# Score and value steps of an attention pair placed in twos, with a new order of all steps

**Profile.** The page is one execution under the profiler, slowest core; times in us unless marked ns, Lnnn a source line. Parts: engine busy times, 40 slices in busy tenths (PEclk is TensorE's granted clock), DMA queues, the critical chain, the costliest instruction groups (busy, mean ns, idle before and its releaser), DMA issues.

```text
span 1306.9 us, 20304 instructions
## 1 busy us (share of the span) xinstructions
PE 1191.7 (91%) x7102; PEld 762.6 (58%) x7102; DVE 807.4 (62%) x1595; ACT 887.9 (68%) x1971; POOL 526.5 (40%) x444
## 2 busy tenths in 40 slices
PE   5799998898988989888999899999999999999965
PEld 4466565465654556645556466665666666665644
DVE  4645747785477845777645865485648664674443
ACT  2577767469665687655976678679777878678711
POOL 2655546964469645596511721031013201221021
PEclk9799999999989999998999999999999999999976
DMA  5222000000000000000000002300000000000000
GB/s 182 77 76 72 21 1 25 1 2 9 2 9 1 1 1 9 9 16 3 1 25 10 25 9 46 69 1 9 9 1 1 9 9 1 1 2 1 9 1 9
DMA packets 37316, 24.80 MB, mean 19 GB/s; under 512 B 18656, under 2 KB 31328, under 8 KB 37216
## 3 DMA queue, kind: packets, MB, share of 16 engines
q1 hardware_dynamic: 36640, 22.45, 6.1%
q10 hardware_dynamic: 576, 1.05, 0.2%
HBM read 17.20 MB, written 6.29 MB: 18 GB/s over the span
## 4 chain that ended last, share of the span: by engine, by line
PE 73%; DVE 12%; issue 5%; ACT 5%; POOL 3%; DMA 1%; SPq 0%; DVEq 0%; POOLq 0%; ACTq 0%
PE pj_bank L984 16%; PE o_bank L1009 15%; PE s_pair L973 14%; PE pj_bank L852 5%; PE pj_bank L1021 5%; PE pj_bank L854 4%; PE pj_bank L853 4%; PE pj_bank L993 2%; PE pj_bank L1055 2%; DVE rot_b L1435 2%; PE pj_bank L1071 2%; DVE negmax L1447 2%; ACT arena L1212 1%; PE pj_bank L1035 1%; PE pj_bank L929 1%
## 5 line engine op out<-in xcount | busy, mean ns | idle before, releaser
L1447 DVE TENSOR_REDUCE negmax<-s_pair 128x2 f32<-128x1024 f32 x256 | 310.6, 1214 | 174.6 <-PE s_pair L973 174.2
L1222 ACT COPY arena<-pj_bank 128x512 f32<-128x512 f32 x512 | 281.4, 594 | 139.2 <-PE pj_bank L984 137.1
L1212 ACT ACTIVATE arena<-s_pair,negmax 128x512 f32<-128x512 f32 x512 | 353.4, 703 | 20.7 <-DVE negmax L1447 20.3
L984 PE MATMUL pj_bank<-ident,arena 128*128 128x128 f32 x2048 | 289.8, 283 | 9.0 <-ACT c_probsT L1258 3.8
L984 PEld LDWEIGHTS pj_bank<-ident,arena 128*128 128x128 f32 x2048 | 229.4, 143 | 92.1 <-issue 52.8
L1009 PE MATMUL o_bank<-arena,v_sb 128*64 128x512 f32 x1024 | 244.4, 607 | 0.0
L784 POOL TENSOR_TENSOR r_in<-recips,ones 128x512 f32<-128x512 f32 x64 | 66.9, 1046 | 411.6 <-DVE recips L1455 371.7
L762 POOL TENSOR_TENSOR rot_b<-rot_b,rope_cs 128x512 f32<-128x512 f32 x96 | 124.7, 1299 | 79.6 <-DVE rot_b L1435 79.6
L973 PE MATMUL s_pair<-k_hi,q_hi 64*128 64x512 f32 x512 | 130.7, 507 | 9.1 <-ACT arena L1212 8.7
L1009 PEld LDWEIGHTS o_bank<-arena,v_sb 128*64 128x64 f32 x1024 | 65.2, 137 | 115.3 <-issue 96.3
L1212 ACT ACTIVATION_READ_ACCUMULATOR arena<-s_pair,negmax 128x1 f32 x512 | 110.0, 215 | 0.0
(11 more groups left out here) (172 smaller groups left out, 1828.3 us busy)
## 6 DMA issues: line engine op xcount, KB each, us to landing
stage<-w SPq DMA_DIRECT2D x11, 256.0 KB, 2.9
vw_s<-x_new SPq DMA_DIRECT2D x8, 256.0 KB, 2.6
vw<-vw_s SPq DMA_DIRECT2D x32, 64.0 KB, 2.2
arena<-w ACTq DMA_DIRECT2D x4, 256.0 KB, 5.0
x_sb<-x SPq DMA_DIRECT2D x4, 256.0 KB, 3.5
cqT<-w SPq DMA_DIRECT2D x2, 512.0 KB, 8.6
wo<-w SPq DMA_DIRECT2D x2, 512.0 KB, 7.4
kw_s<-h_hi SPq DMA_DIRECT2D x4, 256.0 KB, 2.4
```

Source lines behind the costliest of these rows:

```text
L984: ins = pe.transpose(pj("t", g, i)[:, t * P:(t + 1) * P], probs[:, g % 2, t, head, kt * P:(kt + 1) * P], ident[:, :])
L1212: act.activation(probs[:, g % 2, t, head, :], scores("sm", g, t)[:, head, :], ACT.Exp, bias=negmax[:, g % 2, t, head:head + 1], accum_out= ...
L1222: act.copy(probsT[:, i // 2, i % 2, :], pj("t", g, i)).then_inc(S["pt_made"], 1)
L1447: dve.tensor_reduce(negmax[:, g % 2, t, :], scores("sm", g, t)[:, :, :], AX_X, ALU.max, negate=True).then_inc(S["max_made"], 1)
```

**Timings so far.**

| | before |
|---|---|
| median of 3 runs | 1305.99 us (1301.68 to 1308.82) |
| the profiled execution | 1308.69 us, span 1306.9 us |
| TensorE (PE) busy | 1191.7 us, 91% |
| ScalarE (ACT) busy | 887.9 us, 68% |
| VectorE (DVE) busy | 807.4 us, 62% |
| GpSimd (POOL) busy | 526.5 us, 40% |
| PE busy from 340 to 500 us (layer 0) | 143.86 of 160 us |
| PE busy from 830 to 985 us (layer 1) | 153.56 of 155 us |

**Reference program.**

```python
def _attn(x, ctx, Wq, Wk, Wv, Wo, bo, heads):      # layer 1; layer 0 also rotates q and k
    q = (x @ Wq).reshape(b, n, heads, -1)
    k = (ctx @ Wk).reshape(b, j, heads, -1)
    v = (ctx @ Wv).reshape(b, j, heads, -1)
    sim = jnp.einsum('bihd,bjhd->bhij', q, k) * scale
    attn = jax.nn.softmax(sim, axis=-1)
    out = jnp.einsum('bhij,bjhd->bihd', attn, v).reshape(b, n, -1)
    return out @ Wo + bo
...
x = _attn(h, h, ...) + x          # 512 x 512 scores per head
x = _attn(h, context, ...) + x    # 512 x 32 scores per head
x = _ff(h, ...) + x
```

**Modification.** In the table, `sm` and `av` now have two times a pair and not four, and each time places two steps right behind one another. All times of the pairs, the units and the steps that run once are new; those of the units and the once-only steps are left out here. No instruction is added or taken away.

```diff
 PAIR_TIMES = {
     True: {                                # layer 0
-        "q": (-10.024,),
...
-        "k": (-9.419,),
...
-        "sm": (5.767, 7.05, 8.349, 10.212),
-        "max": (4.621, 6.113, 7.045, 11.909),
-        "exp": (6.789, 6.838, 8.233, 8.831, 9.42, 12.593, 12.594, 17.798),
...
-        "t": (21.872, 22.797, 23.753, 24.307, 24.345, 25.423, 25.845, 26.416),
-        "tc": (22.216, 23.711, 23.751, 23.918, 24.135, 26.097, 26.263, 26.676),
-        "av": (29.155, 29.319, 29.394, 29.967),
+        "q": (-22.542,),
...
+        "k": (-13.127,),
...
+        "sm": (0.312, 6.512),
+        "max": (5.859, 6.455, 12.181, 14.856),
+        "exp": (2.732, 2.755, 2.76, 2.888, 10.554, 10.834, 12.021, 12.69),
...
+        "t": (18.285, 18.847, 19.601, 20.042, 20.219, 20.337, 22.986, 24.863),
+        "tc": (17.01, 17.445, 17.503, 19.383, 19.523, 19.599, 22.646, 25.908),
+        "av": (23.301, 27.962),
...
     False: {                               # layer 1
-        "sm": (5.049, 7.364, 13.191, 14.074),
...
-        "av": (25.689, 26.112, 31.768, 32.784),
+        "sm": (0.296, 6.63),
...
+        "av": (23.36, 27.825),
...
+TOGETHER = {"sm": 2, "av": 2}
...
         for g in range(UNITS * PAIRS):
             for name, times in PAIR_TIMES[g < B * PAIRS].items():
+                n = TOGETHER.get(name, 1)
                 for i, t in enumerate(times):
-                    add(t + PERIOD * g, name, g, *([i] if len(times) > 1 else []))
+                    for j in range(n):
+                        add(t + PERIOD * g, name, g, *([n * i + j] if n * len(times) > 1 else []))
```

More of the change, by code:

```diff
@@ L92 @@
     True: {
-        "q": (-10.024,),
-        "rot_q": (-11.188,),
-        "hi_q": (-6.894,),
-        "lo_q": (1.163,),
-        "k": (-9.419,),
-        "rot_k": (-10.347,),
-        "hi_k": (-6.261,),
-        "lo_k": (-1.954,),
-        "sm": (5.767, 7.05, 8.349, 10.212),
-        "max": (4.621, 6.113, 7.045, 11.909),
-        "exp": (6.789, 6.838, 8.233, 8.831, 9.42, 12.593, 12.594, 17.798),
[L104 to L107, removed]
@@ L108 @@
-        "t": (21.872, 22.797, 23.753, 24.307, 24.345, 25.423, 25.845, 26.416),
-        "tc": (22.216, 23.711, 23.751, 23.918, 24.135, 26.097, 26.263, 26.676),
-        "av": (29.155, 29.319, 29.394, 29.967),
-        "o": (32.178,),
+        "q": (-22.542,),
+        "rot_q": (-16.29,),
+        "hi_q": (-12,),
+        "lo_q": (-7.497,),
+        "k": (-13.127,),
+        "rot_k": (-7.874,),
+        "hi_k": (-9.372,),
+        "lo_k": (-3.342,),
+        "sm": (0.312, 6.512),
+        "max": (5.859, 6.455, 12.181, 14.856),
@@ L112 @@
+        "exp": (2.732, 2.755, 2.76, 2.888, 10.554, 10.834, 12.021, 12.69),
+        "recip": (21.036,),
+        "spread": (21.037,),
+        "r": (27.805,),
+        "rc": (27.51,),
+        "t": (18.285, 18.847, 19.601, 20.042, 20.219, 20.337, 22.986, 24.863),
+        "tc": (17.01, 17.445, 17.503, 19.383, 19.523, 19.599, 22.646, 25.908),
+        "av": (23.301, 27.962),
+        "o": (34.093,),
     },
     False: {
-        "q": (-3.207,),
-        "hi_q": (-3.56,),
-        "lo_q": (-1.38,),
@@ L117 @@
-        "k": (-3.103,),
-        "hi_k": (-1.163,),
-        "lo_k": (-1.085,),
-        "sm": (5.049, 7.364, 13.191, 14.074),
[L121 to L128, removed]
@@ L129 @@
-        "av": (25.689, 26.112, 31.768, 32.784),
-        "o": (37.864,),
+        "q": (-7.492,),
+        "hi_q": (-7.626,),
+        "lo_q": (-0.626,),
+        "k": (-11.169,),
+        "hi_k": (-11.487,),
+        "lo_k": (-4.945,),
+        "sm": (0.296, 6.63),
+        "max": (5.149, 6.442, 12.251, 14.93),
+        "exp": (3.957, 4.066, 4.397, 5.205, 8.971, 12.3, 12.47, 12.58),
+        "recip": (21.746,),
+        "spread": (19.699,),
+        "r": (24.689,),
+        "rc": (24.521,),
+        "t": (19.658, 19.857, 19.922, 19.967, 23.127, 24.542, 24.671, 26.247),
@@ L131 @@
+        "tc": (19.584, 19.764, 20.05, 20.389, 23.412, 23.949, 23.957, 26.306),
+        "av": (23.36, 27.825),
+        "o": (34.691,),
     },
@@ L134 @@
     True: {
[L135 to L178, removed]
+        "norm0": (-35.582,),
+        "root0": (-33.776, -27.445, -26.425, -25.755),
+        "normalise0": (-23.346,),
+        "turn0": (-26.613,),
@@ new lines @@
+        "shift0": (-20.75,),
+        "high0": (-26.012,),
+        "low0": (-21.759,),
+        "v": (-19.368, -0.246, 4.016, 16.968, 43.062, 43.175, 62.137, 82.377),
+        "bias0": (25.726,),
+        "out": (148.606, 148.607, 151.195, 151.816),
+        "res0": (157.911,),
+        "norm1": (158.305,),
+        "root1": (158.938, 159.494, 159.706, 161.009),
+        "normalise1": (163.457,),
+        "bias1": (222.361,),
+        "turn1": (161.725,),
+        "shift1": (166.804,),
+        "high1": (162.175,),
@@ new lines @@
+        "low1": (166.788,),
+        "load": (115.742,),
+        "cq": (169.849, 173.141, 178.418, 179.187, 184.738, 190.893, 203.034, 207.841),
+        "rot_cq": (170.787, 178.553, 184.495, 184.69, 189.148, 196.665, 208.313, 210.71),
+        "cs": (177.349, 187.012, 199.706, 214.238),
+        "turn_c": (183.498, 189.933, 205.963, 219.303),
+        "cmax": (183.539, 191.422, 209.864, 219.55),
+        "csub": (180.257, 191.001, 209.053, 216.66),
+        "cexp": (180.599, 193.915, 210.694, 219.133),
@@ new lines @@
+        "csum": (187.889, 199.9, 217.007, 225.49),
+        "cnorm": (187.612, 200.243, 216.172, 221.978),
+        "turn_p": (200.666, 207.796, 225.12, 227.165),
+        "cout": (220.72, 221.89, 222.833, 222.916),
+        "res1": (227.613,),
+        "norm2": (228.156,),
+        "root2": (228.378, 229.021, 229.679, 229.768),
+        "normalise2": (231.162,),
+        "bias2": (241.143,),
+        "turn2": (229.501,),
+        "shift2": (235.441,),
+        "high2": (230.046,),
+        "low2": (231.595,),
@@ L179 @@
+        "gate": (236.255, 236.571, 238.33, 238.363),
+        "gelu": (235.556, 236.42, 236.477, 236.485),
+        "fout": (241.494, 242.375, 242.492, 244.11),
+        "res2": (248.341,),
     },
     False: {
[L181 to L223, removed]
+        "norm0": (-36.191,),
+        "root0": (-32.755, -31.82, -31.619, -31.557),
@@ new lines @@
+        "normalise0": (-29.22,),
+        "turn0": (-22.571,),
+        "shift0": (-15.299,),
+        "high0": (-17.893,),
+        "low0": (-5.945,),
+        "v": (-3.526, -0.623, 11.908, 12.206, 26.027, 42.761, 47.697, 48.342),
+        "bias0": (78.588,),
+        "out": (148.77, 152.553, 152.778, 152.803),
+        "res0": (155.156,),
+        "norm1": (155.568,),
+        "root1": (156.709, 157.272, 163.092, 163.595),
+        "normalise1": (169.342,),
+        "bias1": (187.532,),
+        "turn1": (167.986,),
@@ new lines @@
+        "shift1": (172.063,),
+        "high1": (172.062,),
+        "low1": (158.436,),
+        "cs": (175.616, 177.911, 191.218, 195.203),
+        "turn_c": (177.702, 185.417, 196.655, 202.146),
+        "cmax": (181.985, 188.471, 199.566, 202.247),
+        "csub": (166.02, 174.145, 191.536, 193.962),
+        "cexp": (178.389, 184.783, 195.414, 198.19),
+        "csum": (190.559, 193.456, 203.397, 203.938),
+        "cnorm": (175.072, 175.496, 203.266, 206.47),
+        "turn_p": (194.54, 198.448, 207.468, 208.359),
@@ new lines @@
+        "cout": (196.852, 197.233, 204.538, 204.539),
+        "res1": (209.297,),
+        "norm2": (209.545,),
+        "root2": (209.591, 212.592, 214.244, 218.609),
+        "normalise2": (218.671,),
+        "bias2": (211.559,),
+        "turn2": (216.516,),
+        "shift2": (223.862,),
+        "high2": (218.104,),
+        "low2": (212.91,),
+        "gate": (227.985, 230.72, 238.632, 238.668),
+        "gelu": (227.517, 234.066, 236.581, 240.069),
+        "up": (229.798, 235.351, 241.966, 246.125),
@@ L224 @@
+        "hid": (234.164, 242.743, 247.639, 252.365),
+        "fout": (247.883, 248.275, 251.454, 252.262),
+        "res2": (256.82,),
     },
@@ L226 @@
 ONCE_TIMES = {
-    ("ada", 0): (-135.703,),
-    ("vecs", 0): (-38.502,),
+    ("ada", 0): (-335.872,),
+    ("vecs", 0): (-120.396,),
     ("whi",): (
-        -170.45, -115.08, -108.143, -99.113, -24.843, -23.245, -15.399, -0.08, 31.431, 450.087, 467.537, 485.052,
-        528.964, 554.804, 556.83, 613.961, 614.7),
+        -251.816, -137.36, -83.412, -77.033, -72.005, -26.378, -0.021, 30.202, 30.816, 437.937, 454.194, 464.926,
+        523.399, 552.47, 556.059, 612.572, 629.826),
     ("wlo",): (
-        -50.114, -18.362, -10.586, -9.605, -0.436, 0.373, 10.575, 17.723, 30.693, 471.542, 475.305, 530.379,
-        540.968, 584.696, 592.755, 656.263, 657.896),
@@ L235 @@
[L235 to L267, removed]
+        -133.892, -64.791, -48.758, -20.156, -19.593, 17.72, 20.556, 39.175, 44.912, 452.69, 494.493, 531.247,
+        546.682, 564.555, 573.211, 685.723, 709.03),
+    ("wld",): (-71.128, -18.492, 21.347, 81.688, 233.571, 409.112, 432.817, 466.401, 483.916, 531.461, 598.102),
```

(32 more changed lines are left out.)

**After the run.** Change in run time: -6.3%.

The changed kernel takes 1223.16 us (1219.43 to 1224.35, 4 runs) against 1305.1 us: 82 us less, a ratio of 0.9367 with a 95% interval from 0.9334 to 0.9400.

The account below looks back on a forecast made before the run. The prediction took TensorE's time as the bound: 23 us saved on switches less 6 us for value steps, about 17 us net, with new score-bank waits about won back, gave 1288 us, range 1264 to 1318.

Parts of the forecast that it names:

- the price of a switch: Score steps of both layers: going into and out of 64-row matmuls costs some 0.18 us; 128 times saved, 23 us.
- TensorE's own time is what can be saved, and new waits are what can be added.: Where the change acts: TensorE, busy 1191.7 of 1306.9 us, sets the time and waits only 8.7 us for score banks.
- The term for the value steps: Layer 0: value steps standing in twos instead of fours add 32 switches at the same estimated price, costing 6 us.
- The feared side: Two score banks, filled by each two: waits of 0.3 us at each of 128 twos cost 38 us, ending at 1327 us.

**Why the prediction was wrong.**

The prediction was 1288 us with a range from 1264 to 1318, and a chance of 0.60 for faster; the kernel takes 1223 us, down from 1305. The direction held. The size failed, at two steps: idle time and clock that the new order of all steps won back had no term, and the price of a switch was put too low. That the direction held is in part luck: more than half of the gain, 45.6 of 82 us, came through what the prediction did not count. A unit, below, is one batch in one layer, and a two is two score steps placed back to back.

**The step that failed most: "TensorE's own time is what can be saved, and new waits are what can be added."** The prediction looked at one wait, that for a score bank (8.7 us in all), and counted no other idle time that could be won. But TensorE stood idle for 115 us. In layer 0 a unit of 168 us had 16 us of idle time: 5.7 us in front of the transposes behind the layer norms, 3.3 us for a bank that the cross-attention held, 2.2 us for a gelu, and more. The change gives new times to all these steps, and the prediction had no term for them. The run with the new order, but with the score steps set apart again, took 1260.1 us: the order alone brings 45.6 us, more than half of the gain. It does so in layer 0, where a unit falls from 167.7 to 150.4 us, its idle time from 16.2 to 4.9 us; in layer 1, with 1.5 us of idle time a unit, the order alone brings nothing (140.0 against 139.8 us).

**A second part of the same step: the clock.** In layer 0, behind its first unit, the granted clock (the mean share of its full speed that TensorE was given) was 0.94 to 0.96 before and is 1.00 after. In the run with the new order and the score steps apart it is 1.00 too, and a unit's busy time fell with it, from 151.6 to 145.5 us for the same matmuls. With the transposes behind two layer norms moved to wait again, in an otherwise unchanged new kernel, the clock fell back to 0.96 in layer 0, and the time rose by 58 us: in the profiles, 42.6 us of idle time, and 13.0 us of busy time for the same work. Not every wait cost clock: in the kernel before, four transposes behind a wait of 2.75 us took 1.12 us in one unit and 0.66 us in another. What decides it no run here shows.

**The step that was mis-sized: the price of a switch.** The mechanism was right: TensorE pays each time it goes from 128-row matmuls to the 64-row score matmuls and back. It was put at 0.18 us for each of 128 twos, 23 us, and it is 0.29 us, 37 us (1260.1 us with the score steps apart, 1223.2 us with them in twos); of TensorE's busy time alone, 32.2 us, 0.25 us each. The price was read inside the score step alone, where it is right: a two takes 1.59 us and two single steps 1.78. But the neighbours pay too. With the steps apart the rows of the transposes of the probabilities grew by 16.2 us (274.0 to 290.2), those of the score matmuls by 8.5; such rows overlap, so they do not add up to the 32.2 us, but both sides of the seam pay. A group of transposes that stood alone between two score steps took 0.58 us; in a run of six groups one takes 2.89 / 6 = 0.48. The 0.19 us inside and the 0.10 us outside come to 0.29. The Trainium skill, "TensorEngine Tiling (Array Packing)", Key Properties, says that a change of the tiling mode drains TensorE; the rows agree that each change costs, and give its price here, but no run shows that a drain is what costs it.

**The term for the value steps fits, but was not isolated.** Four value steps back to back became two and two in layer 0; the forecast was 6 us more, and the rows of the value matmuls grew from 244.4 to 249.5 us. The clock rose at the same time, their neighbours are not in these rows, and no run put the fours back.

**The feared side did not come, but it is real.** The prediction expected waits of a few tenths of a microsecond in some pairs for the score banks, won back elsewhere. In the new order there is 1.0 us of it in all, where the kernel before had 8.7. Put into the old order, the score twos of layer 1 alone made the kernel slower, 1339.3 against 1305.7 us, with 35.0 us of waits for score banks. Here the twos and the order of the pairs belong together.

The main cause of the 82 us is thus a sum: 45.6 us from the new order of all other steps, through waits and clock of layer 0, and 37 us from the score twos, in both layers. What remains open is which of the moved steps took away which wait.

**What to carry to other kernels.**

When a change gives a new order to all steps, take the idle time of the bounding engine apart stage by stage before saying what can be won: 91% busy over the span hid a layer with a tenth of idle time at a lower clock. A price of switching between two kinds of matmul is read from both sides of the seam, the step and its neighbours. Joining steps that share a small ring of buffers paid here only with an order that also moved the work that frees the buffers: the same kind of joining cost 33.6 us without it.

**What the runs showed of the hardware.**

- Setting a score step next to another saved 0.29 us of the kernel's time. In the timeline 0.19 us of it lies inside the score steps and 0.10 us in the 128-row matmuls beside them.
- Waits of TensorE could cost more than their length: 42.6 us of idle time put back came with 13.0 us more busy time for the same 7102 matmuls, and the granted clock in layer 0 fell from 1.00 to 0.96.
- The same wait of TensorE, 2.75 us, was followed by slow matmuls in one unit (four transposes in 1.12 us) and not in another (0.66 us).
- Moving two groups of four transposes six places forward in each unit of one layer cost 58 us, 4.7% of the kernel, though not one instruction was added.
